# Turns of keys and values in the first projections, two orders of VectorE, and the place of one small store

### Which function is being tuned?

```python
xn = _layernorm(x)                                   # 2 x 4096 x 2048
q, k, v = xn @ Wq, xn @ Wk, xn @ Wv                  # 16 heads of 128
scores = einsum('bqhd,bkhd->bhqk', q, k)             # causal, window 2048
attn = softmax(where(mask, -inf, scores) / sqrt(128))
s = einsum('bhqk,bkhd->bqhd', attn, v) @ Wo
xq = activation_quant(rms_norm(xn))
p = silu(xq @ sign(W_g).T) * (xq @ sign(W_u).T)      # 8192 hidden
g = silu(p @ sign(W_d).T)
out = x + s * g
```

### What was edited?

It has five parts. The first 56 units run in another order: after the four units of the first values, one unit of the keys of block b and one unit of the values of block b+1 in turns. Tiles are transposed at unit 2i-4, the first key weights are laid out by head and loaded in four pieces, each behind a tile of x, and the first query weights are loaded behind tile 17 instead of tile 9. The store of the scales, which stood on SyncE's queue ahead of the mask load and of the last blocks' stores, is issued behind unit 160. Beside the projections, VectorE scales the probabilities of tile j right after the last eviction of the transposes of tile j-1, no longer just ahead of the maximum of tile j+1. Beside the gate, VectorE's list is written out anew: the hidden half n-1 now comes after the last transposes' eviction and after the scaling of the next probabilities, and the scaled gate comes after the first of the three evictions. The up product is cut at 12 instead of 10.

```diff
@@ -79,6 +79,13 @@
 NUNIT = 4 * len(BLOCKS)
 UNIT0 = 56
 
+
+ORDER0 = [0, 1, 2, 3]
+for _b in range(4):
+    for _s in range(4):
+        ORDER0 += [8 * _b + 4 + _s, 8 * _b + 8 + _s]
+ORDER0 += range(36, UNIT0)
+
 QUARTER = {("k", 0): (WA, 0), ("k", 1): (WA, 1), ("v", 1): (WA, 2), ("q", 2): (WA, 3), ("k", 3): (WA, 4), ("v", 3): (WA, 5),
            ("v", 0): (WB, 0), ("q", 1): (WB, 1), ("k", 2): (WB, 2), ("v", 2): (WB, 3), ("q", 3): (WB, 4),
            ("q", 0): (WX, 0)}
@@ -91,14 +98,12 @@
 
 def tile_at(i):
 
-    if i < 4:
-        return i
-    return (36, 39, 41, 43)[i - 20] if i >= 20 else max(4, 2 * i - 5)
+    return max(0, 2 * i - 4)
 
 
 def quantized_at(i):
 
-    return tile_at(i + 2) if i < 22 else (45, 48)[i - 22]
+    return tile_at(i + 2) if i < 22 else (44, 47)[i - 22]
 
 
 def evicted_after(i):
@@ -160,7 +165,7 @@
         if n == 32:
             steps.append(("last",))
         if n <= 32:
-            steps += [("t", j - 1, 0), ("u", n, 0, 10), ("t", j - 1, 1), ("u", n, 10, 16), ("t", j - 1, 2)]
+            steps += [("t", j - 1, 0), ("u", n, 0, 12), ("t", j - 1, 1), ("u", n, 12, 16), ("t", j - 1, 2)]
         else:
             steps.append(("u", n, 0, 16))
     return steps + [("out",)]
@@ -335,6 +340,7 @@
         s_gs = sem("s_gs")
         s_silu = sem("s_silu")
         s_gate = sem("s_gate")
+        s_wk0 = [sem(f"s_wk0{i}") for i in range(4)]
         s_sa = sem("s_sa")
         s_tw = sem("s_tw")
         s_p = sem("s_p")
@@ -354,30 +360,35 @@
 
         @block.tensor
         def _(e):
-            def project(u, k0, k1):
+            def project(u, k0, k1, m=0):
 
                 kind, g, b = BLOCKS[u // 4]
                 sub = u % 4
                 base, n = QUARTER[kind, g]
-                bank = BANK[u % 4] if u < UNIT0 else BANK[6 + u % 2]
+                bank = BANK[m % 4] if u < UNIT0 else BANK[6 + u % 2]
                 if k0 == 0:
-                    e.wait_ge(s_w[base], 16 * (n + 1))
-                    if 4 <= u < UNIT0:
-                        e.wait_ge(s_ev0, u - 3)
+                    if (kind, g) == ("k", 0):
+                        e.wait_ge(s_wk0[sub], 16)
+                    else:
+
+                        e.wait_ge(s_w[base], 16 * (n if base == WA else n + 1))
+                    if 4 <= m and u < UNIT0:
+                        e.wait_ge(s_ev0, m - 3)
                     elif UNIT0 <= u < UNIT0 + 2:
                         e.wait_ge(s_ev0, UNIT0)
                         e.wait_ge(s_tqe, CT - OT0)
                     elif u >= UNIT0:
                         e.wait_ge(s_ev, u - UNIT0 - 1)
                 for k in range(k0, k1):
-                    w0 = base + k * 512
                     if kind == "v":
+                        w0 = base + k * 512
                         tt = 4 * b + sub
                         x0 = xn_col(tt) + k * 128
                         mm = e.matmul(bank, AR[:, x0:x0 + 128], AR[:, w0:w0 + 512],
                                       start=(k == 0), stop=(k == DC - 1))
                     else:
-                        mm = e.matmul(bank, AR[:, w0 + sub * 128:w0 + (sub + 1) * 128],
+                        w0 = base + sub * 2048 + k * 128
+                        mm = e.matmul(bank, AR[:, w0:w0 + 128],
                                       tokens(0, b if kind == "k" else 4 + b, k),
                                       start=(k == 0), stop=(k == DC - 1))
                 if k1 == DC:
@@ -551,12 +562,13 @@
                 elif step == "tq":
                     transpose_xq(i)
                 else:
-                    kind, _, b = BLOCKS[i // 4]
+                    u = ORDER0[i]
+                    kind, _, b = BLOCKS[u // 4]
                     if kind == "v":
-                        e.wait_ge(s_tne, 2 * (4 * b + i % 4 + 1))
-                    elif i % 4 == 0:
+                        e.wait_ge(s_tne, 2 * (4 * b + u % 4 + 1))
+                    elif u % 4 == 0:
                         e.wait_ge(s_tne, 2 * (4 * (b if kind == "k" else 4 + b) + 4))
-                    project(i, 0, DC)
+                    project(u, 0, DC, i)
             for step in beside_projections():
                 if step[0] == "mm":
                     project(*step[1:])
@@ -735,11 +747,13 @@
                 if step[0] == "mm" and step[3] == DC:
                     evict(step[1])
                 elif step[0] == "s":
-                    if step[1] > 0:
-                        probabilities(step[1] - 1)
+                    if step[1] == 1:
+                        probabilities(0)
                     maximum(step[1])
                 elif step[0] == "t" and step[2] == 2:
                     evict_part(*step[1:])
+
+                    probabilities(step[1] + 1)
                 elif step[0] == "av":
                     context(step[1])
 
@@ -803,38 +817,46 @@
                 e.wait_ge(s_c, summed("u21", q))
                 hidden(UW7, 2, OP + 2 * q, 1, 2 * OP + 4 * q + 4)
 
-            for step in beside_gate():
-                if step[0] == "g" and step[3] == DC:
-                    n = step[1]
-                    if n == 0:
-                        e.wait_ge(s_cb, 16)
-                    e.wait_ge(s_g, n + 1)
-                    e.tensor_tensor(SILB[n % 2], BANK[6], f32(CBC + (n % 2) * 1024, 512), ALU.mult).then_inc(s_gs, 1)
-                elif step[0] == "u" and step[3] == DC:
-                    n = step[1]
-                    hc, qb = divmod(n, 2)
-                    c0 = h_col(hc) + qb * 512
-                    e.wait_ge(s_silu, n + 1)
-                    e.wait_ge(s_u, n + 1)
-                    e.tensor_tensor(AR[:, c0:c0 + 512], BANK[7], SILB[n % 2], ALU.mult).then_inc(s_gate, 1)
-                elif step[0] == "s":
-                    probabilities(step[1] - 1)
-                    maximum(step[1])
-                elif step[0] == "last":
-                    probabilities(NQT - 1)
-                elif step[0] == "t":
-                    evict_part(*step[1:])
-                elif step[0] == "av":
-                    context(step[1])
-                elif step[0] == "out":
-                    sums_of_tokens()
-                    for n in range(32):
-                        if n == 24:
-                            sums_of_weights(0, 0)
-                        e.wait_ge(s_o, n + 1)
-                        if n >= 8:
-                            e.wait_ge(s_sst[n % 8], 16 * (n // 8))
-                        e.tensor_copy(f32(so_col(n % 8), 512), BANK[n % 8]).then_inc(s_oe, 1)
+            def scaled_gate(n):
+                if n == 0:
+                    e.wait_ge(s_cb, 16)
+                e.wait_ge(s_g, n + 1)
+                e.tensor_tensor(SILB[n % 2], BANK[6], f32(CBC + (n % 2) * 1024, 512), ALU.mult).then_inc(s_gs, 1)
+
+            def hidden_half(n):
+                hc, qb = divmod(n, 2)
+                c0 = h_col(hc) + qb * 512
+                e.wait_ge(s_silu, n + 1)
+                e.wait_ge(s_u, n + 1)
+                e.tensor_tensor(AR[:, c0:c0 + 512], BANK[7], SILB[n % 2], ALU.mult).then_inc(s_gate, 1)
+
+
+
+            for n in range(2 * OP):
+                j = 96 + n
+                if 1 <= n <= 32:
+                    probabilities(j - 1)
+                if n > 0:
+                    hidden_half(n - 1)
+                if n < 34 and n % 2 == 1:
+                    context((n + 93) // 2)
+                if n < 32:
+                    maximum(j)
+                if n <= 32:
+                    evict_part(j - 1, 0)
+                scaled_gate(n)
+                if n <= 32:
+                    evict_part(j - 1, 1)
+                    evict_part(j - 1, 2)
+            hidden_half(2 * OP - 1)
+            sums_of_tokens()
+            for n in range(32):
+                if n == 24:
+                    sums_of_weights(0, 0)
+                e.wait_ge(s_o, n + 1)
+                if n >= 8:
+                    e.wait_ge(s_sst[n % 8], 16 * (n // 8))
+                e.tensor_copy(f32(so_col(n % 8), 512), BANK[n % 8]).then_inc(s_oe, 1)
 
             for q in range(NP):
                 a, b = OP + 2 * q, OP + 2 * q + 1
@@ -910,17 +932,18 @@
                     e.wait_ge(s_tq, i - OT0)
                 e.activation(f16(XQB, 2048), f32(XC, 2048).bitcast(I32), AF.Identity).then_inc(s_xq, 1)
 
-            def evict(u):
+            def evict(m):
+                u = ORDER0[m]
                 b = u // 4
                 half = AR[:, ev_col(b % 2):ev_col(b % 2) + 2048]
                 if u % 4 == 0 and b >= 2:
                     e.wait_ge(s_evst[b % 2], 16 * (b // 2))
-                e.wait_ge(s_pg, u + 1)
+                e.wait_ge(s_pg, m + 1)
                 if BLOCKS[b][0] == "v":
                     dst = half.rearrange("p (h t n) -> p h t n", h=4, t=4)[:, :, u % 4, :]
-                    e.copy(dst, BANK[u % 4].rearrange("p (h n) -> p h n", h=4)).then_inc(s_ev0, 1)
```

(40 more changed lines are left out.)

### What does the profiler show before the change?

One profiled execution on the slowest core, in us unless ns is written; L12 is line 12 of the kernel. 1 busy time (PEld: TensorE's weight loads), 2 busy tenths in 40 slices (PEclk: granted clock), 3 DMA queues, 4 the chain that ended last, 5 costly groups with the idle time before them and its releaser, 6 DMA issues.

```text
span 2712.4 us, 39229 instructions; the slowest of 8 cores (2702.9 to 2712.4 us)
## 1 busy us (share of the span) xinstructions
PE 2552.5 (94%) x14368; PEld 1279.2 (47%) x14368; DVE 1277.9 (47%) x2114; ACT 1201.4 (44%) x1127; POOL 367.7 (14%) x448
## 2 busy tenths in 40 slices
PE   4899799999999999998888899999999999999998
PEld 2444355555555555544444444444444444444443
DVE  3364255555555555555555531476666761001011
ACT  4566244444444444555655610345545443233231
POOL 0000000000000000000000000255554452000000
PEclk9999899999999999999999999999999999999999
DMA  7655613322330324522332267755565658877581
GB/s 187 171 156 123 142 55 81 88 64 83 87 86 28 105 65 107 144 72 51 76 76 51 38 139 139 141 93 92 111 114 105 116 101 183 194 159 133 115 168 44
DMA packets 113947, 290.46 MB, mean 107 GB/s; under 512 B 10848, under 2 KB 52320, under 8 KB 109024
## 3 DMA queue, kind: packets, MB, share of 16 engines
q0 software_dynamic: 37568, 163.60, 32.9%
q1 hardware_dynamic: 72736, 99.18, 12.0%
q10 hardware_dynamic: 3456, 25.17, 3.0%
HBM read 358.68 MB, written 63.44 MB: 156 GB/s over the span
## 4 chain that ended last, share of the span: by engine, by line
PE 80%; issue 7%; DVE 5%; ACT 4%; DMA 3%; SPq 1%; DVEq 0%; ACTq 0%; POOL 0%; POOLq 0%
PE sc L526 12%; PE pa L380 12%; PE sc L601 10%; PE pa L377 9%; PE pa L526 5%; PE pav L450 4%; PE pa L601 4%; PE pav L407 4%; PE sc L400 3%; PE sc L380 3%; PE sc L504 3%; DVE sc L711 2%; PE pav L526 2%; PE sc L377 2%; PE pav L601 2%
## 5 line engine op out<-in xcount | busy, mean ns | idle before, releaser
L990 ACT ACTIVATE AR<-AR 128x2048 f16<-128x2048 bf16 (+1 forms) x192 | 360.0, 1906 | 289.9 <-DMA AR<-wd 197.9
L983 ACT COPY AR<-pav 128x1024 bf16<-128x1024 bf16 x190 | 192.3, 1012 | 459.8 <-PE pav L407 459.8
L380 PE MATMUL pa<-AR 128*128 128x512 bf16 x1536 | 367.7, 380 | 8.8 <-ACT AR L921 8.8
L526 PE MATMUL sc<-AR 128*128 128x512 f16 x1552 | 341.3, 379 | 1.2 <-DVE AR L837 1.2
L711 DVE CUSTOM_DVE_ANT_0 sc<-sc,MASK 128x1920 f32<-128x1920 f32 x128 | 277.0, 2164 | 107.8 <-PE sc L400 107.6
L601 PE MATMUL sc<-AR 128*128 128x512 bf16 x1280 | 286.7, 379 | 0.0
L377 PE MATMUL pa<-AR 128*128 128x512 bf16 x1152 | 274.5, 379 | 0.0
L974 ACT ACTIVATE AR<-sc,smx 128x2176 bf16<-128x2176 f32 x128 | 266.1, 2079 | 5.6 <-DVE smx L714 5.2
L526 PEld LDWEIGHTS sc<-AR 128*128 128x128 f16 x1552 | 151.7, 98 | 184.7 <-issue 1.7
L407 PE MATMUL pav<-IDN,AR 128*128 128x128 bf16 x2368 | 199.4, 219 | 36.3 <-DVE AR L702 17.3
L407 PEld LDWEIGHTS pav<-IDN,AR 128*128 128x128 bf16 x2368 | 154.9, 98 | 130.2 <-issue 77.4
(11 more groups left out here) (119 smaller groups left out, 2931.8 us busy)
## 6 DMA issues: line engine op xcount, KB each, us to landing
AR<-wg POOLq DMA_DIRECT2D x64, 512.0 KB, 5.3
AR<-wu POOLq DMA_DIRECT2D x64, 512.0 KB, 5.9
AR<-wd POOLq DMA_DIRECT2D x64, 512.0 KB, 6.7
AR<-x_tm ACTq DMA_DIRECT2D x16, 1024.0 KB, 6.7
d_v<-AR SPq DMA_DIRECT2D x24, 512.0 KB, 2.9
d_k<-AR SPq DMA_DIRECT2D x24, 512.0 KB, 5.4
AR<-d_k POOLq DMA_DIRECT2D x16, 768.0 KB, 6.0
AR<-d_v POOLq DMA_DIRECT2D x16, 768.0 KB, 7.8
```

Of the source, the lines that this page charges most:

```text
L380: mm = e.matmul(bank, AR[:, w0 + sub * 128:w0 + (sub + 1) * 128], tokens(0, b if kind == "k" else 4 + b, k), start=(k == 0), stop=(k == DC ...
L526: mm = e.matmul(BANK[m % 8], f16(w0 + k * 128, 128), a[:, k], start=(k == 0), stop=(k == 7))
L983: e.copy(AR[:, c0 + r0 * 128:c0 + r1 * 128], PT[:, 0:(r1 - r0) * 128]).then_inc(s_pt, 1)
L990: e.sign(out, AR[:, w0:w0 + 2048]).then_inc(s_sign, 1)
```

### What were the times without the change?

| what | value |
|---|---|
| time, median of 3 | 2712.31 us (2711.63 to 2712.91) |
| profiled execution, its time | 2713.97 us |
| its span (slowest core; all cores 2702.9 to 2712.4) | 2712.4 us |
| TensorE busy | 2552.5 us, 94% |
| VectorE, ScalarE, GpSimd busy | 1277.9 (47%), 1201.4 (44%), 367.7 us (14%) |
| TensorE busy in 0 to 60 us | 20.5 us |
| in 100 to 120 us | 10.7 us, granted clock 0.74 |
| in 280 to 320 us | 25.4 us |
| in 420 to 1200 us | 763.7 us |
| in 1200 to 1560 us | 302.4 us |
| in 1600 to 2650 us | 1047.7 us |
| DMA busy share in 0-20, 20-40, 80-100 us | 0.88, 1.00, 0.84 |
| SyncE's queue: issue of the mask load (from 260.94 us), of the next block's store (from 270.29 us) | 9.27 us, 10.44 us |

### Did it help?

The edit saved 3.4% of the run time.

The changed kernel takes 0.9658 of the time before, 95% interval 0.9629 to 0.9686. Its profiled execution took 2619.31 us (a second one 2619.47 us), against 2712.31 us before: 93 us less. The forecast was 2636 us, between 2615 and 2664. Executions in which one die ran at a lower granted clock are left out of the ratio and of the times given here.

A forecast was written before the change was run, and what follows sets the result against it. The prediction took TensorE, busy 94% of the span, as the bound. Terms of 45 + 12 + 13 + 9 = 79 us took 2712 to 2633 us, set at 2636 for new waits, between 2615 and 2664.

The forecast's parts named there:

- step on the gate: Beside the gate: both evictions ahead of the hidden half win back 45 of 56.3 us of TensorE waits.
- step on the probabilities: Beside the projections: scaling right behind the exponential ends most of 17.3 us of transposes' waits, 12 us.
- step on the store: At the joint: without the scales' store blocking SyncE's queue, 13 of 14.1 us of TensorE waits go.
- step on the start: At the start: keys loaded in pieces let tiles come first, 9 of 14.8 us; moved query weights' load, 0.
- way to the other side: Beside the projections: VectorE, at 96 tiles' exponentials, evicts units late, 0.9 us each, 86 us, about 2719 us; slower 0.04.

### Why was the prediction right on the whole, and wrong in its terms?

The forecast was 2636 us and the kernel took 2619.3 us. **The main cause of the gain is VectorE's order beside the gate.** An eviction of 0.21 us stood in VectorE's list behind the hidden half (the product of the gate's SiLU and the up product), which waits for the SiLU, and TensorE's product with the values waited up to 2.7 us for that eviction in every second step. With only this order put back in the changed kernel, the stage beside the gate took 442.2 us instead of 382.9, and the kernel 2683.7 us instead of 2619.3. With the hidden half then moved behind that one eviction and nothing else, the stage took 396.4 us.

| term | forecast | measured | shown by |
|---|---|---|---|
| order beside the gate | -45 | -60 | the stage's length; order put back alone: 2683.7 us |
| probabilities beside the projections | -12 | -19 | put back alone: 2638.6 us |
| the scales' store moved away from the joint | -13 | -14 | first scores 300.2 before, 286.3 with the first part put back |
| first units, transposes, loads | -9 | 0 | first part put back alone: no difference |
| query weights' load moved | 0 | 0 | load put back alone: 2619.6 us |
| sum | -79, taken as -76 | -93 | |

- **The step on the gate was right for its larger row, wrong on the second, and too small.** The forecast put two waits down to the small eviction behind the hidden half: 39.9 us ahead of the product with the values and 16.4 us ahead of the second transposes. It took 45 of these 56.3 us, with a discount for a round of maximum, exponential, SiLU and hidden half that might hold VectorE. With the hidden half moved behind the eviction alone, the waits of the first kind went from 41.2 us to nothing and the stage became 46 us shorter. The waits of the second kind stayed, 9.6 us against 10.7, so the small eviction is not their cause; the rest of the new order removes them and is worth 13.5 us. That rest has two candidates, the probabilities placed in VectorE's wait for the SiLU and the scaled gate placed behind the first eviction; they were not tried apart. Altogether two steps take 20.13 us in the changed kernel, 3.73 us less than the 23.86 before, and 16 times 3.73 is 60 us: the discount was not needed.
- **The step on the probabilities failed in its size.** It took 12 of 17.3 us as "most of the waits". All of them went, and they had cost more than they show: with the old place put back alone, waits of 15.2 us returned, that stage became 18.2 us longer and the kernel took 2638.6 us. A wait recorded as 0.66 us made four tiles 0.81 us longer (36.18 against 35.37 us), because the record counts only the idle time behind the modelled end of the matmul ahead, and matmuls that follow each other closely overlap by 0.15 us there. The same is seen beside the gate, where the two waits of a pair of steps are 3.65 us and the pair is 3.73 us longer. A sum of short waits of TensorE was a lower bound here, and discounting it was wrong.
- **The step on the store was right in place and size, wrong in the reason.** The forecast said that SyncE's queue stood blocked, from issues of 9.27 and 10.44 us, and counted 13 us for the waits at the joint, where the first projections end and the attention begins. With the store put back in the changed kernel the issues took 0.39 and 0.92 us, yet the stores of keys and queries landed some 38 and 26 us after their issue, TensorE waited 14.0 and 5.3 us at the joint, and the kernel was 22 us slower. What is held is the DMA engines: 50 GB/s at a busy share of 0.93, against 230 GB/s at 0.93 without the store. The Trainium skill, "DMA: Bandwidth & Descriptors", section "Why small descriptors are slow (HBM only)", names a fixed overhead for each packet and 32 bytes of metadata for each operation. By that rule a transfer of 4-byte pieces is nearly all overhead, and the trace agrees in direction: 4 KB took 16.8 us to land even where it now stands, in a quiet stretch. It does not agree in size: 32 bytes more for each of 1,024 values are 33 KB, an estimate from that section's figure, while the page of the profile after has stores of 512 KB landing in 3.0 and 6.3 us in the median. What makes the single values so slow is open. The same page's section "Queues, rings and completion order" says that an engine takes its queues in turns by packet, so pieces of one queue delay another's; no run here separates the queues. In the quiet stretch the store holds nobody on the path: TensorE was busy without a break from 810 to 846 us, and the store was issued at 816 us.
- **The step on the start failed.** It counted 9 us for tiles that come first, and 0 for the query weights' load, whose stall was to move. A unit is 16 matmuls into one bank. On the slowest cores the changed kernel is 8.2 us ahead at unit 13, close to the 9, and 18 us ahead at unit 15, which starts at 97.3 us instead of 115.8: the late tile of the old order is gone. It holds that to unit 30. Then it loses all of it. One wait of 11.1 us comes from a tile that landed 17.5 us after its issue, beside the query weights, as forecast; with that load put back behind tile 9 a wait of 12.8 us came up near 110 us instead, and the time stayed at 2619.6 us. **What the forecast left out is two more waits of 4.6 us**, which have nothing to do with the load: they stay, at 188 and 204 us, with the load put back. In them a value unit waits for the eviction of a tile transposed just before it, and ScalarE first has to evict and convert a quantized tile and to normalize the next one. Before the change the values of four tiles followed each other and the keys' units lay between such rounds; that this spacing is what had kept the waits short is read from the timelines and was not tried. Behind each of the three waits TensorE's next 16 matmuls took 5.0 to 6.2 us instead of 3.6, and the granted clock of 120 to 200 us was 0.89 where it had been 1.00. The waits of 20.4 us and these slower units, 6.5 us, make 27 us; the old order lost 4 us in the same units. At unit 36 the changed kernel is 4.8 us behind; it ends the 56 units 1.2 us ahead, since later waits of the old order are gone too. With the whole first part put back alone the kernel took 0.9659 of the time before, against 0.9658: the part is worth nothing.
- **The way to the other side did not come.** VectorE, standing at each exponential beside the projections, was to evict units late. It did stand there, 106 us in 94 waits of up to 1.2 us. But TensorE had no wait for such an eviction but one of 2.1 us, at the stage's end, and the stage became 19 us shorter. Two banks serve these units in turns, so an eviction has the length of a unit to spare; how much of that was left was not measured.

The terms were 15, 7 and 1 us too little and 9 us too much, and 3 us were taken off for new waits. That the sum still fell into the range is in part luck: 2619.3 us lies only 4 us above its lower end, and had the start given the 9 us that were counted for it, with the other terms as measured, the kernel would have come to about 2610 us, below the range. What stays open: the parts put back alone add up to 64 + 19 + 22 + 0 = 105 us, more than 93. The store delays the first scores by 21 us in the new order of the first units and by 14 in the old one, so these two act on each other; by what path was not tried. Of the 64 us for the order beside the gate the stage shows 59 in the median of the cores, and up to 65 on the slowest.

### What carries over to other kernels?

In an engine's list, put what has its input and is waited for ahead of what must itself wait, however short it is: an eviction of 0.21 us behind a wait for the SiLU cost 46 us over 16 rounds. When a lead is won at the start of a pipeline, follow the schedule to the stage's end: the 18 us won by unit 15 were spent by unit 36, in a loop through another engine that the old order had kept apart. Keep a store of single 4-byte values away from transfers that somebody waits for: here it cost 14 to 22 us at one place and nothing at another. And do not discount short waits of a busy TensorE: here they cost more than the trace shows.

### What did the runs show of the hardware that was not expected?

- A store of 4 KB in single values of 4 bytes brought the DMA traffic of the slowest core down from 225 to 230 GB/s to 48 to 50 GB/s for 20 us, at a busy share of 0.93 and more, and other stores landed 26 and some 38 us after their issue. Beside no other urgent transfer it still took 16.8 us to land.
- A wait of TensorE that the trace shows as 0.66 us costs 0.81 us of time: two matmuls recorded as 0.59 us long let the next instruction start after 0.44 us when nothing is waited for. With the old place of the probabilities put back, 23 recorded waits of 15.2 us stood for 18.2 us of time.
